# One round of units in four with samples on partitions, in a DLRM interaction kernel

## The chip, the cores and the metric

One core of one Trainium2 chip runs the kernel. The metric is device time in microseconds (us) of one execution. Before the change the median of three runs is 481.1 us (480.73 to 481.41).

## The reference

A batch of 1024 samples, 32 embedding tables with rows of 64 numbers, one 64x64 matrix for each of the 496 pairs of tables, and three dense layers behind it. All is fp32.

```python
II, JJ = np.triu_indices(32, k=1)                  # 496 pairs i < j
e = stack([tbl_f[ids[:, f]] for f in range(32)])   # [1024, 32, 64]
z = sum(e, axis=-1)                                # [1024, 32]
outer = einsum('bpd,pde,bpe->bp', e[:, II], kernels, e[:, JJ])
h = concat([z, outer, dense_ctx], axis=1)          # 32 + 496 + 16 columns
h = maximum(h @ W_top1 + b_top1, 0)                # 512
h = maximum(h @ W_top2 + b_top2, 0)                # 256
y = h @ W_top3
```

## The kernel before, in words

The batch is cut into 4 blocks of 256 samples (W). GpSimd gathers rows of two tables at a time (a *pair*; 16 pairs a block, 4 gathers a pair) into `x_nat`, with samples on partitions (L315). TensorE transposes a pair into PSUM (L430), and ScalarE copies it to `x2` (L342), where each column of 128 partitions holds the two tables' 64 numbers for one sample. VectorE also reduces each gathered pair for z (L385).

A *unit* is one `x2` pair against another: its matmuls multiply K matrices with `x2` of the first pair (L450 for partitions 0 to 63, L452 for 64 to 127). Two units make a *super*, 64 supers a block, 256 in all; a super's result fills one slot of `t_ps` (two PSUM banks of 512 columns, T_SLOTS = 3). VectorE multiplies it with `x2` of the second pair into `prod` (L404, or L400 for the inner units, for which ScalarE first copies half of `x2` to `x_other`, L350). That is the *product* of the super. What is left is a sum over 64 partitions for each column. TensorE does it with a matrix of ones: two supers are a *round*, and a round's four matmuls (L468) add into two rows of `z_ps` for each of four groups of 32 rows. Sixteen rounds fill `z_ps` (a *generation*, 8 in all); ScalarE then copies it to `z_sb` (L360). The sums of a block's embeddings go through `xt_ps` as well (L477, L355, L356). Layers 1 to 3 follow (L504, L511, L524, L535).

The order on each engine comes from one list, `plan`, built at compile time from assumed costs: a pair is due every 5 us, a unit counts 0.95, a round of sums 1.0. All engines walk it and take their part of each entry. Sums come in batches (`SUM_BATCHES` = 4, 3, 3, 3, 3 rounds), three units or more behind the last product that they need. Engines wait for each other by semaphores: TensorE's unit s for product s-3 (`s_prod`), VectorE's product for a free slot of `prod` (16 of them, `s_sum`), a pair's transposes for the copy of the pair before (`s_x2`), and GpSimd's gather for one of 8 slots of `x_nat`.

Of the kernel before, what the change touches and what calls it, by code (L numbers as in the profile page):

```python
# [92 lines left out]
def build(nc, ids, tables, kmat, dense_t, w1, b1, w2, b2, w3, out):  # L93
    fp32, i32 = mybir.dt.float32, mybir.dt.int32
    ALU = mybir.AluOpType
    RELU = mybir.ActivationFunctionType.Relu

    T_SLOTS = 3
    P_SLOTS = 16
    X_SLOTS = 16 // CHUNKS  # L100
# [6 lines left out]
    SUM_BATCHES = [4, 3, 3, 3, 3]  # L107
    assert sum(SUM_BATCHES) == ROUNDS_A_Z

    with ExitStack() as ctx:  # L110
# [13 lines left out]
        x_nat = sb("x_nat", [PART, X_SLOTS, CHUNKS, 2 * D])  # L124
# [29 lines left out]
        s_sum = sem("sum_rounds_done")  # L154
        s_xsum = sem("embedding_sums_done")
# [11 lines left out]
        ALL_ROUNDS = BLOCKS * ROUNDS  # L167
# [15 lines left out]
        now, units, rounds, pairs, others, batches, due, summed = 0.0, 0, 0, 0, 0, 0, 0, 0  # L183
        while units < ALL_S:
            if pairs < PAIRS and now >= FIRST + EVERY * (pairs + 1) and units >= (pairs // NF - 1) * S:
# [4 lines left out]
            elif pairs_needed(units) <= pairs:  # L190
# [7 lines left out]
                if units - SUM_LAG >= A_ROUND * (rounds + SUM_BATCHES[batches % len(SUM_BATCHES)]):  # L198
                    for _ in range(SUM_BATCHES[batches % len(SUM_BATCHES)]):
                        plan.append(("sum", rounds))  # L200
                        rounds += 1
                        now += ROUND
                    batches += 1
# [63 lines left out]
        def _(sp):  # L267
# [53 lines left out]
        def _(act):  # L321
# [13 lines left out]
            for what, n in plan:  # L335
                if what == "pair":
                    b, m = pair_m(n)
                    if b >= X_BLOCKS:

                        act.wait_ge(s_prod, (b - X_BLOCKS + 1) * S)  # L340
                    act.wait_ge(s_xt, n + 1)
                    nc.scalar.copy(x2_of(b)[:, m, :], xt_ps[:, 0:W]).then_inc(s_x2, 1)  # L342
                elif what == "other":
# [8 lines left out]
                elif what == "embedding sums":  # L352
                    act.wait_ge(s_const, 5)
# [16 lines left out]
        def _(dve):  # L370
# [5 lines left out]
            nc.vector.memset(z_sb[:, LAST_Z, :], 0.0).then_inc(s_const, 1)  # L376
            for what, s in plan:
                if what == "pair":
                    b, m = pair_m(s)
                    slot = s % X_SLOTS  # L380
                    if b > 1:
# [231 lines left out]
```

## Time and profile before

| | us |
|---|---|
| median of 3 runs | 481.1 |
| profiled execution | 480.71 |
| its span, first to last instruction | 478.9 |
| TensorE busy (matmul) | 443.6 |
| VectorE busy | 322.4 |
| GpSimd busy | 242.3 |
| ScalarE busy | 46.4 |

The granted TensorE clock is 0.996 of full speed over the span. The gathers end at 322 us; the units go on until about 423 us; the dense layers of the first half and the last three rounds of sums follow, and then the rest of the layers. A matmul of the program in fp32 shows as two instructions in the trace. In a timeline row an "x6" with one duration is a run of six instructions with no idle time between them.

### The profile page before, as it was taken

How to read it: one execution, taken by the hardware profiler on the slowest of the kernel's cores; microseconds unless marked ns; L12 is line 12 of the kernel's file. 1: busy time of each engine (PE TensorE's matmuls, PEld its weight loads, DVE VectorE, ACT ScalarE, POOL GpSimd, SP SyncE). 2: the span in 40 equal slices, each digit the busy share in tenths (PEclk: the TensorE clock that was granted, in tenths of full speed). 3: DMA queues.
4: the chain of work that ended last, by engine and by line, in shares of the span. 5: the costliest groups of instructions: out<-in, count | busy, mean ns of one | idle time of the engine just before them, and what ended most of it. 6: DMA issues, size and time to landing. Idle time of an engine off the chain costs nothing.

```text
span 478.9 us, 8131 instructions
## 1 busy us (share of the span) xinstructions
PE 443.6 (93%) x3328; PEld 255.9 (53%) x3328; DVE 322.4 (67%) x332; ACT 46.4 (10%) x104; POOL 242.3 (51%) x261
## 2 busy tenths in 40 slices
PE   0278999999999999999999999999999999999997
PEld 0154665646665556555656555665566556543432
DVE  1155888867887778787878878788768777831011
ACT  1101001110111011001111010010100000001101
POOL 6777777777777777777777777770000000000000
PEclk9998999999999999999999999999999999999999
DMA  4444453112223111111111111110000000000000
GB/s 159 115 126 146 117 156 85 27 28 51 70 49 92 29 28 27 29 26 29 27 27 29 26 29 27 27 29 2 1 0 1 1 1 1 2 0 0 1 0 0
DMA packets 12198, 19.42 MB, mean 41 GB/s; under 512 B 5089, under 2 KB 5217, under 8 KB 12162
## 3 DMA queue, kind: packets, MB, share of 16 engines
q0 software_dynamic: 8192, 8.40, 8.9%
q1 hardware_dynamic: 3682, 10.36, 6.7%
q8 instruction: 27, 0.44, 0.4%
q10 hardware_dynamic: 288, 0.13, 0.2%
q14 instruction: 9, 0.07, 0.1%
HBM read 18.88 MB, written 0.00 MB: 39 GB/s over the span
## 4 chain that ended last, share of the span: by engine, by line
PE 45%; POOL 39%; issue 13%; DMA 2%; DVE 0%; POOLq 0%
POOL x_nat L315 39%; PE t_ps L450 21%; PE z_ps L468 11%; PE t_ps L511 4%; PE t_ps L524 3%; PE t_ps L452 2%; PE xt_ps L511 2%; DMA x_nat<-in_tbl,ids_all 2%; PE xt_ps L430 1%; PE z_ps L511 1%; PE t_ps L504 0%; PE t_ps L535 0%; PE xt_ps L504 0%; DMA ids_all<-in_ids 0%; DVE k_sb L415 0%
## 5 line engine op out<-in xcount | busy, mean ns | idle before, releaser
L404 DVE TENSOR_TENSOR prod<-t_ps,x 128x1024 f32<-128x1024 f32 x240 | 278.6, 1215 | 73.3 <-PE t_ps L452 73.3
L315 POOL DMA_INDIRECT x_nat<-in_tbl,ids_all x256 | 241.8, 945 | 78.9 <-issue 76.8
L450 PE MATMUL t_ps<-x,k_sb 64*128 64x256 f32 x1024 | 254.7, 391 | 3.7 <-ACT x L342 1.9
L452 PE MATMUL t_ps<-x,k_sb 64*128 64x256 f32 x960 | 242.2, 394 | 0.0
L450 PEld LDWEIGHTS t_ps<-x,k_sb 64*128 64x128 f32 x1024 | 182.3, 189 | 57.7 <-issue 38.3
L452 PEld LDWEIGHTS t_ps<-x,k_sb 64*128 64x128 f32 x960 | 170.8, 189 | 0.0
L468 PE MATMUL z_ps<-prod,select 128*32 128x512 f32 x1024 | 118.2, 596 | 0.0
L468 PEld LDWEIGHTS z_ps<-prod,select 128*32 128x32 f32 x1024 | 29.2, 109 | 66.3 <-issue 45.7
L430 PE MATMUL xt_ps<-ident,x_nat 128*128 128x128 f32 x128 | 28.9, 309 | 27.3 <-DMA x_nat<-in_tbl,ids_all 23.7
L342 ACT COPY x<-xt_ps 128x256 f32<-128x256 f32 x64 | 23.8, 373 | 248.8 <-PE xt_ps L430 248.8
L430 PEld LDWEIGHTS xt_ps<-ident,x_nat 128*128 128x128 f32 x128 | 13.2, 145 | 61.9 <-DMA x_nat<-in_tbl,ids_all 31.9
L385 DVE TENSOR_REDUCE x_sums<-x_nat 128x4 f32<-128x256 f32 x64 | 26.2, 410 | 21.5 <-DMA x_nat<-in_tbl,ids_all 21.5
L415 DVE TENSOR_SCALAR k_sb<-t_ps,b_sb 128x512 f32<-128x512 f32 x5 | 3.8, 751 | 37.1 <-PE t_ps L511 20.8
L400 DVE TENSOR_TENSOR prod<-t_ps,x 128x1024 f32<-128x1024 f32 x16 | 19.5, 1219 | 12.2 <-PE t_ps L452 12.2
L511 PE MATMUL t_ps<-z_sb,w_sb 128*128 128x512 f32 x40 | 18.0, 597 | 0.0
L452 PE MATMUL t_ps<-x_other,k_sb 64*128 64x256 f32 x64 | 17.4, 392 | 0.0
L524 PE MATMUL t_ps<-k_sb,w_sb 128*128 128x512 f32 x32 | 14.2, 598 | 0.9 <-issue 0.9
L511 PEld LDWEIGHTS t_ps<-z_sb,w_sb 128*128 128x128 f32 x40 | 7.4, 190 | 10.1 <-issue 10.1
L360 ACT COPY z_sb<-z_ps 128x512 f32<-128x512 f32 x8 | 4.7, 585 | 80.8 <-PE z_ps L468 80.8
L452 PEld LDWEIGHTS t_ps<-x_other,k_sb 64*128 64x128 f32 x64 | 11.2, 187 | 0.0
L524 PEld LDWEIGHTS t_ps<-k_sb,w_sb 128*128 128x128 f32 x32 | 5.9, 190 | 9.2 <-issue 9.2
L350 ACT COPY x_other<-x 64x512 f32<-64x512 f32 x16 | 9.8, 616 | 0.3
(32 smaller groups left out, 41.8 us busy)
## 6 DMA issues: line engine op xcount, KB each, us to landing
k_sb<-in_kmat SPq DMA_DIRECT2D x16, 512.0 KB, 3.3
x_nat<-in_tbl,ids_all POOLq DMA_INDIRECT x256
w_sb<-in_w SPq DMA_DIRECT2D x4, 256.0 KB
w_sb<-in_w SPq DMA_DIRECT2D x1, 512.0 KB
w_sb<-in_w SPq DMA_DIRECT2D x2, 128.0 KB
z_sb<-in_dense_t SPq DMA_DIRECT2D x2, 64.0 KB, 4.1
ids_all<-in_ids ACTq DMA_DIRECT2D x1, 96.0 KB, 3.6
ids_all<-in_ids ACTq DMA_DIRECT2D x1, 32.0 KB, 1.7
```

Of the source, the lines that this page charges most:

```text
L315: nc.gpsimd.indirect_dma_start(x_nat[:, slot, c, D * r:D * r + D], None, tables[f], bass.IndirectOffsetOnAxis(ap=ids_all[:, at:at + 1], ax ...
L342: nc.scalar.copy(x2_of(b)[:, m, :], xt_ps[:, 0:W]).then_inc(s_x2, 1)
L350: nc.scalar.copy(x_other[D:PART, k % O_SLOTS, :, :], x2_of(b)[0:D, a + 1:a + 2 * SUB:2, :])\
L385: nc.vector.tensor_reduce(x_sums[:, b % 2, :, 2 * m:2 * m + 2], x_nat[:, slot, :, :].rearrange("p c (f d) -> p c f d", d=D), mybir.AxisLis ...
L400: nc.vector.tensor_tensor(dst, src, xj, ALU.mult).then_inc(s_prod, 1)
L404: last = nc.vector.tensor_tensor(dst[:, :, at:at + n, :], src[:, :, at:at + n, :], xj, ALU.mult)
L430: last = nc.tensor.transpose(xt_ps[:, c * PART:c * PART + PART], x_nat[:, slot, c, :], ident[:, :])
L450: nc.tensor.matmul(t_ps[:, s % T_SLOTS, j * W:j * W + W], k_sb[0:D, at], x2_of(b)[0:D, a, :], start=True, stop=True)
L452: last = nc.tensor.matmul(t_ps[:, s % T_SLOTS, HB + j * W:HB + j * W + W], k_sb[D:PART, at], second, start=True, stop=True)
L468: last = nc.tensor.matmul(z_ps[ROWS * c:ROWS * c + ROWS, :], selector(k), prod[:, s % P_SLOTS, c % 2 * HB:c % 2 * HB + HB], start=(k == 0) ...
L511: last = nc.tensor.matmul(bank(q + r), w1_sb[:, zt, (n + r) * PART:(n + r) * PART + PART], z_sb[:, zt, cols(h)], start=False, stop=(gen == ...
L524: last = nc.tensor.matmul(bank(q), w2_sb[:, k, n * PART:n * PART + PART], h1_sb[:, k, cols(h)], start=(k == 0), stop=(k == N1 - 1))
```

## The change

Eight of the 32 rounds of each block (`NAT_ROUNDS`), such whose four units share their first pair and have four consecutive second pairs, are computed the other way round: `x2` of the first pair is the stationary operand and 512 columns of K stream, so that samples lie on partitions in `t_ps`. A super of such a round holds 128 samples of all four units. VectorE multiplies by the gathered rows in `x_nat` as they are (into `prod_nat`, 2 slots), and ScalarE sums 64 columns at a time with an accumulating copy: 16 copies a super, each giving one column of `z_nat`. At the end of a generation TensorE transposes `z_nat` into `z_ps` by four matmuls with the identity ("nat sums"), added to what the other 12 rounds have left there. `x_nat` holds two whole blocks for that, and GpSimd's first gather of a block waits for the products of the block two before. `prod` shrinks from 16 slots to 8, sums come in batches of three rounds, and x leaves PSUM by VectorE in place of ScalarE.

```diff
+NAT_ROUNDS = [3, 6, 9, 11, 18, 21, 25, 28]
-    P_SLOTS = 16
-    X_SLOTS = 16 // CHUNKS
+    P_SLOTS = 8
+    NAT_SLOTS = 2
+    X_SLOTS = 8
-    SUM_BATCHES = [4, 3, 3, 3, 3]
+    NAT_LAG = 2
+    A_BATCH = 3
...
         while units < ALL_S:
+            while reduced < len(NAT_SUPERS) and NAT_SUPERS[reduced] + NAT_LAG < units:
+                plan.append(("reduce", NAT_SUPERS[reduced]))
+                reduced += 1
...
# GpSimd
+                if n % NF == 0 and b >= X_BLOCKS:
+                    pool.wait_ge(s_prod, (b - X_BLOCKS + 1) * S)
...
# ScalarE
-                if what == "pair":
-                    b, m = pair_m(n)
-                    if b >= X_BLOCKS:
-                        act.wait_ge(s_prod, (b - X_BLOCKS + 1) * S)
-                    act.wait_ge(s_xt, n + 1)
-                    nc.scalar.copy(x2_of(b)[:, m, :], xt_ps[:, 0:W]).then_inc(s_x2, 1)
+                elif what == "reduce":
+                    rnd, c = n // A_ROUND, n % A_ROUND
+                    gen, q = rnd // ROUNDS_A_Z, NAT_SUPERS.index(n)
+                    act.wait_ge(s_prod, n + 1)
+                    if gen >= 2:
+                        act.wait_ge(s_zps, gen - 1)
+                    for r in range(2):
+                        for k in range(2 * A_ROUND):
+                            for e in range(2):
+                                at = r * HB + k * PART + e * D
+                                row = ROWS * (2 * (k // SUB) + r) + 2 * (rnd % ROUNDS_A_Z) + e
+                                part = prod_nat[:, q % NAT_SLOTS, at:at + D]
+                                last = nc.scalar.activation(part, part, COPY,
+                                                            accum_out=z_nat[:, gen % 2, c, k % SUB, row:row + 1])
+                    last.then_inc(s_nat, 1)
...
# VectorE
                 if what == "pair":
+                    dve.wait_ge(s_xt, s + 1)
+                    nc.vector.tensor_copy(x2_of(b)[:, m, :], xt_ps[:, 0:W]).then_inc(s_x2, 1)
...
+                if s in NAT_SUPERS:
+                    q = NAT_SUPERS.index(s)
+                    if q >= NAT_SLOTS:
+                        dve.wait_ge(s_nat, q - NAT_SLOTS + 1)
+                    at = PART * round_units(s // A_ROUND % ROUNDS)[0][1]
+                    view = lambda t: t.rearrange("p (r e) -> p r e", r=2)
+                    xj = x_nat[:, b % X_BLOCKS, s % A_ROUND, at:at + HB].unsqueeze(1).broadcast_to([PART, 2, HB])
+                    nc.vector.tensor_tensor(view(prod_nat[:, q % NAT_SLOTS, :]), view(t_ps[:, s % T_SLOTS, :]), xj,
+                                            ALU.mult).then_inc(s_prod, 1)
+                    continue
...
# TensorE
+                if s in NAT_SUPERS:
+                    a = units[0][0]
+                    samples = slice(s % A_ROUND * PART, s % A_ROUND * PART + PART)
+                    k = s % S // A_ROUND * A_ROUND * SUB
+                    for r in range(2):
+                        rows = slice(D * r, D * r + D)
+                        last = nc.tensor.matmul(t_ps[:, s % T_SLOTS, HB * r:HB * r + HB], x2_of(b)[rows, a, samples],
+                                                k_sb[rows, k * PART:k * PART + HB], start=True, stop=True)
+                    last.then_inc(s_t, 1)
+                    return
...
+            def nat_sums(gen):
+                pe.wait_ge(s_nat, len([s for s in NAT_SUPERS if s // A_ROUND // ROUNDS_A_Z <= gen]))
+                for c in range(CHUNKS):
+                    for j in range(SUB):
+                        at = j * W + c * PART
+                        last = nc.tensor.matmul(z_ps[:, at:at + PART], z_nat[:, gen % 2, c, j, :], ident[:, :],
+                                                start=False, stop=True, skip_group_check=True)
+                last.then_inc(s_zps, 1)
```

Since all engines walk one plan, the change moves work on all of them. VectorE before, in block 0 from the product of super 17 to that of super 26 (L404 is a product, L385 the reduction of a gathered pair):

```order
L404 TENSOR_TENSOR prod<-t_ps,x 128x1024 [waits t_ready,sum_rounds_done] x3
L385 TENSOR_REDUCE x_sums<-x_nat 128x2x2 [waits gathered2]
L404 TENSOR_TENSOR prod<-t_ps,x 128x1024 [waits t_ready,sum_rounds_done] x3
L385 TENSOR_REDUCE x_sums<-x_nat 128x2x2 [waits gathered3]
L404 TENSOR_TENSOR prod<-t_ps,x 128x1024 [waits t_ready,sum_rounds_done] x4
```

And after, from the product of super 18 to that of super 25 (L450 is a product with samples on partitions, L466 one of the other kind, L429 the copy of x out of PSUM); supers 18 and 19 are round 9, supers 22 and 23 round 11:

```order
L450 TENSOR_TENSOR prod_nat<-t_ps,x_nat 128x1024 [waits nat_sums_done,t_ready]
L429 COPY x<-xt_ps 128x256 [waits x_transposed]
L434 TENSOR_REDUCE x_sums<-x_nat 128x2x2 [waits gathered1]
L450 TENSOR_TENSOR prod_nat<-t_ps,x_nat 128x1024 [waits nat_sums_done,t_ready]
L466 TENSOR_TENSOR prod<-t_ps,x 128x1024 [waits sum_rounds_done,t_ready] x2
L429 COPY x<-xt_ps 128x256 [waits x_transposed]
L434 TENSOR_REDUCE x_sums<-x_nat 128x2x2 [waits gathered2]
L450 TENSOR_TENSOR prod_nat<-t_ps,x_nat 128x1024 [waits nat_sums_done,t_ready] x2
L466 TENSOR_TENSOR prod<-t_ps,x 128x1024 [waits sum_rounds_done,t_ready] x2
L429 COPY x<-xt_ps 128x256 [waits x_transposed]
L434 TENSOR_REDUCE x_sums<-x_nat 128x2x2 [waits gathered3]
```

The copies of x stand between products now, and a product with samples on partitions waits for a reduction of ScalarE, with all later products behind it.

ScalarE before, from the first copy of x_other (L350) to the embedding sums of block 0 (L355, L356); L342 is the copy of x, L360 that of a generation's `z_ps`:

```order
L350 COPY x_other<-x 64x512 [waits x2_ready]
L342 COPY x<-xt_ps 128x256 [waits x_transposed] x5
L350 COPY x_other<-x 64x512 [waits x2_ready]
L342 COPY x<-xt_ps 128x256 [waits x_transposed] x6
L350 COPY x_other<-x 64x512 [waits t_ready,x2_ready]
L342 COPY x<-xt_ps 128x256 [waits x_transposed]
L360 COPY z_sb<-z_ps 128x2x256 [waits sum_rounds_done]
L342 COPY x<-xt_ps 128x256 [waits x_transposed] x2
L355 COPY z_sb<-xt_ps 32x256 [waits embedding_sums_transposed,constants_ready]
```

And after, in the same place, the reductions (L400) of supers 18, 19, 22 and 23, then the copy of x_other (L380) and that of `z_ps` (L406):

```order
L400 ACTIVATE prod_nat,z_nat<-prod_nat 128x64 [waits prod_ready]
L400 ACTIVATE prod_nat,z_nat<-prod_nat 128x64 x15
L400 ACTIVATE prod_nat,z_nat<-prod_nat 128x64 [waits prod_ready]
L400 ACTIVATE prod_nat,z_nat<-prod_nat 128x64 x15
L400 ACTIVATE prod_nat,z_nat<-prod_nat 128x64 [waits prod_ready]
L400 ACTIVATE prod_nat,z_nat<-prod_nat 128x64 x15
L400 ACTIVATE prod_nat,z_nat<-prod_nat 128x64 [waits prod_ready]
L400 ACTIVATE prod_nat,z_nat<-prod_nat 128x64 x15
L380 COPY x_other<-x 64x512 [waits t_ready,x2_ready]
L406 COPY z_sb<-z_ps 128x2x256 [waits z_ps_complete]
```

The copies of x are gone from ScalarE's queue, and 16 reductions for each super with samples on partitions have come in, ahead of copies that TensorE waits for.

TensorE after, at the end of generation 0: the last two rounds of a batch of sums (L542) and the new matmuls (L553), then the transposes of a pair (L492):

```order
L542 MATMUL z_ps<-prod,select 32x512 [waits prod_ready]
L542 MATMUL z_ps<-prod,select 32x512 x3
L542 MATMUL z_ps<-prod,select 32x512 [waits prod_ready]
L542 MATMUL z_ps<-prod,select 32x512 x3
L553 MATMUL z_ps<-ident,z_nat 128x128 [waits nat_sums_done]
L553 MATMUL z_ps<-ident,z_nat 128x128 x3
L492 MATMUL xt_ps<-ident,x_nat 128x128 [waits x2_ready,gathered6]
```

The new matmuls stand right behind the sums, where before the transposes came next.

## Rows read from the trace of the kernel before

**Rows 1.** The page: busy time of each engine, and the chain by engine.

```profile
PE 443.6 (93%) x3328; PEld 255.9 (53%) x3328; DVE 322.4 (67%) x332; ACT 46.4 (10%) x104; POOL 242.3 (51%) x261
...
PE 45%; POOL 39%; issue 13%; DMA 2%; DVE 0%; POOLq 0%
```

**Rows 2.** VectorE's timeline: start us, us, operation, xcount, idle before and its releaser.

```profile
366.87 6.88 DVE L404 TENSOR_TENSOR prod<-t_ps,x 128x1024 f32<-128x1024 f32 x6 [1.78 <-PE t_ps L452]
375.53 6.88 DVE L404 TENSOR_TENSOR prod<-t_ps,x 128x1024 f32<-128x1024 f32 x6 [1.78 <-PE t_ps L452]
384.19 1.23 DVE L400 TENSOR_TENSOR prod<-t_ps,x 128x1024 f32<-128x1024 f32 x1 [1.78 <-PE t_ps L452]
385.33 8.00 DVE L404 TENSOR_TENSOR prod<-t_ps,x 128x1024 f32<-128x1024 f32 x7
395.97 6.88 DVE L404 TENSOR_TENSOR prod<-t_ps,x 128x1024 f32<-128x1024 f32 x6 [2.64 <-PE t_ps L452]
```

**Rows 3.** TensorE's timeline: a batch of three rounds and the super behind it.

```profile
362.91 2.78 PE L468 MATMUL z_ps<-prod,select 128*32 128x512 f32 x24
365.62 0.48 PE L450 MATMUL t_ps<-x,k_sb 64*128 64x256 f32 x1
...
365.94 0.38 PE L450 MATMUL t_ps<-x,k_sb 64*128 64x256 f32 x1
...
366.16 0.38 PE L450 MATMUL t_ps<-x,k_sb 64*128 64x256 f32 x1
```

**Rows 4.** The chain that ended last: start us, us, what.

```profile
431.49 1.06 PE t_ps L504 x4
```

**Rows 5.** TensorE: transposes of a pair and the next unit; then line L430.

```profile
303.80 0.44 PE L430 MATMUL xt_ps<-ident,x_nat 128*128 128x128 f32 x2 [0.44 <-DMA x_nat<-in_tbl,ids_all]
304.17 0.48 PE L450 MATMUL t_ps<-x,k_sb 64*128 64x256 f32 x1
...
L430 PE MATMUL xt_ps<-ident,x_nat x128: 272/327/475, 9.2 to 327.3; 128*128 128x128 f32 x128
```

**Rows 6.** VectorE's timeline: a pair's reduction between products.

```profile
305.39 0.41 DVE L385 TENSOR_REDUCE x_sums<-x_nat 128x4 f32<-128x256 f32 x1
305.71 2.34 DVE L404 TENSOR_TENSOR prod<-t_ps,x 128x1024 f32<-128x1024 f32 x2
```

**Rows 7.** VectorE, line L415: ns min/median/max, first and last start.

```profile
L415 DVE TENSOR_SCALAR k_sb<-t_ps,b_sb x5: 750/751/751, 431.6 to 473.7; 128x512 f32<-128x512 f32 x5
```

**Rows 8.** ScalarE: copies by line, then copies in sequence in its timeline.

```profile
L342 ACT COPY x<-xt_ps x64: 372/372/380, 9.9 to 327.7; 128x256 f32<-128x256 f32 x64
...
L360 ACT COPY z_sb<-z_ps x8: 585/585/585, 84.7 to 442.4; 128x512 f32<-128x512 f32 x8
...
L350 ACT COPY x_other<-x x16: 610/617/618, 20.2 to 383.7; 64x512 f32<-64x512 f32 x16
...
336.81 0.36 ACT L355 COPY z_sb<-xt_ps 32x256 f32<-32x256 f32 x1
337.18 0.36 ACT L356 COPY z_sb<-xt_ps 32x256 f32<-32x256 f32 x1
337.45 1.13 ACT L350 COPY x_other<-x 64x512 f32<-64x512 f32 x2
```

**Rows 9.** VectorE's timeline: its waits for a gather after 70 us.

```profile
74.61 0.42 DVE L385 TENSOR_REDUCE x_sums<-x_nat 128x4 f32<-128x256 f32 x1 [0.50 <-DMA x_nat<-in_tbl,ids_all]
...
84.10 0.42 DVE L385 TENSOR_REDUCE x_sums<-x_nat 128x4 f32<-128x256 f32 x1 [0.64 <-DMA x_nat<-in_tbl,ids_all]
...
248.83 0.42 DVE L385 TENSOR_REDUCE x_sums<-x_nat 128x4 f32<-128x256 f32 x1 [1.85 <-DMA x_nat<-in_tbl,ids_all]
...
299.28 0.42 DVE L385 TENSOR_REDUCE x_sums<-x_nat 128x4 f32<-128x256 f32 x1 [1.55 <-DMA x_nat<-in_tbl,ids_all]
...
308.89 0.42 DVE L385 TENSOR_REDUCE x_sums<-x_nat 128x4 f32<-128x256 f32 x1 [0.83 <-DMA x_nat<-in_tbl,ids_all]
```

**Rows 10.** First gathers of blocks 2 and 3; ScalarE's last z_ps copies of blocks 0, 1.

```profile
162.73 0.94 POOL L315 DMA_INDIRECT x_nat<-in_tbl,ids_all  x1 [0.30 <-issue]
242.63 0.94 POOL L315 DMA_INDIRECT x_nat<-in_tbl,ids_all  x1 [0.30 <-issue]
...
134.66 0.58 ACT L360 COPY z_sb<-z_ps 128x512 f32<-128x512 f32 x1 [4.30 <-PE z_ps L468]
235.71 0.58 ACT L360 COPY z_sb<-z_ps 128x512 f32<-128x512 f32 x1 [5.36 <-PE z_ps L468]
```

More of the change, by code:

```diff
@@ L77, in z_row, with round_units @@
     return rnd // ROUNDS_A_Z * SUB + j, ROWS * c + 2 * (rnd % ROUNDS_A_Z)
+def round_units(rnd):
+    return SUPERS[A_ROUND * rnd] + SUPERS[A_ROUND * rnd + 1]
+for _rnd in NAT_ROUNDS:
+    _units = round_units(_rnd)
+    assert all(unit == (_units[0][0], _units[0][1] + k) for k, unit in enumerate(_units))
 def runs(ms):
@@ L166, in build @@
         ALL_S = BLOCKS * S
-        ALL_ROUNDS = BLOCKS * ROUNDS
+        ALL_GENS = BLOCKS * GENS
+        T_ROUNDS = [g for g in range(BLOCKS * ROUNDS) if g % ROUNDS not in NAT_ROUNDS]
+        BATCHES = []
+        for gen in range(ALL_GENS):
+            here = [g for g in T_ROUNDS if g // ROUNDS_A_Z == gen]
+            BATCHES += [here[k:k + A_BATCH] for k in range(0, len(here), A_BATCH)]
+        T_SUPERS = [s for s in range(BLOCKS * S) if s // A_ROUND % ROUNDS not in NAT_ROUNDS]
+        NAT_SUPERS = [s for s in range(BLOCKS * S) if s // A_ROUND % ROUNDS in NAT_ROUNDS]
         ALL_INNER = [s for s in range(ALL_S) if SUPERS[s % S][0][1] is None]
@@ L182, in build, with sum_batch @@
         plan = []
-        now, units, rounds, pairs, others, batches, due, summed = 0.0, 0, 0, 0, 0, 0, 0, 0
+        now, units, pairs, others, batches, due, summed, reduced = 0.0, 0, 0, 0, 0, 0, 0, 0
+        def sum_batch():
+            nonlocal now, batches
+            for g in BATCHES[batches]:
+                plan.append(("sum", g))
+                now += ROUND
+            gen = BATCHES[batches][-1] // ROUNDS_A_Z
+            batches += 1
+            if batches == len(BATCHES) or BATCHES[batches][0] // ROUNDS_A_Z > gen:
+                plan.append(("nat sums", gen))
         while units < ALL_S:
+            while reduced < len(NAT_SUPERS) and NAT_SUPERS[reduced] + NAT_LAG < units:
+                plan.append(("reduce", NAT_SUPERS[reduced]))
+                reduced += 1
             if pairs < PAIRS and now >= FIRST + EVERY * (pairs + 1) and units >= (pairs // NF - 1) * S:
@@ L197, in build @@
                 now += UNIT
[L198 to L203, printed above, removed]
+                if batches < len(BATCHES) and units - SUM_LAG >= A_ROUND * (BATCHES[batches][-1] + 1):
+                    sum_batch()
                     if summed < due:
@@ L211, in build @@
         plan.append(("layer 1", 0))
-        while rounds < ALL_ROUNDS:
-            plan.append(("sum", rounds))
-            rounds += 1
+        while batches < len(BATCHES):
+            sum_batch()
+        assert reduced == len(NAT_SUPERS) and summed == BLOCKS
         z_order = []
         for what, n in plan:
-            if what == "sum" and n % ROUNDS_A_Z == ROUNDS_A_Z - 1:
-                z_order.append((n // ROUNDS, n % ROUNDS // ROUNDS_A_Z))
+            if what == "nat sums":
+                z_order.append((n // GENS, n % GENS))
             elif what == "embedding sums":
@@ L356, in _ @@
                     nc.scalar.copy(z_sb[D:D + F, LAST_Z, block_cols(n)], xt_ps[0:F, 0:W]).then_inc(s_zout, 1)
-                elif what == "sum" and n % ROUNDS_A_Z == ROUNDS_A_Z - 1:
-                    b, gen = n // ROUNDS, n % ROUNDS // ROUNDS_A_Z
-                    act.wait_ge(s_sum, n + 1)
+                elif what == "reduce":
[13 more added lines that the diff above has]
+                    last.then_inc(s_nat, 1)
+                elif what == "nat sums":
+                    b, gen = n // GENS, n % GENS
+                    act.wait_ge(s_zps, n + 1)
                     nc.scalar.copy(z_sb[:, gen * SUB:gen * SUB + SUB, block_cols(b)],
@@ L429, in pair @@
                 for c in range(CHUNKS):
-                    last = nc.tensor.transpose(xt_ps[:, c * PART:c * PART + PART], x_nat[:, slot, c, :], ident[:, :])
+                    last = nc.tensor.transpose(xt_ps[:, c * PART:c * PART + PART],
+                                               x_nat[:, b % X_BLOCKS, c, 2 * D * m:2 * D * m + 2 * D], ident[:, :])
                 last.then_inc(s_xt, 1)
@@ L550, in _ @@
                     sum_round(n)
+                elif what == "nat sums":
+                    nat_sums(n)
                 elif what == "embedding sums":
```

43 lines of the change are left out of this document (25 added, 18 removed).

## The prediction

> **What bounds the kernel now.** I read the busy shares first, then the chain that ended last, then VectorE's timeline in a stretch without gathers, and from there TensorE's and ScalarE's rows at the same places. TensorE is busy for 443.6 us of 478.9 and VectorE for 322.4 [rows 1], and the chain puts 39% on GpSimd's gathers [rows 1]; both mislead. After 330 us no gather is left, and the rhythm there is one loop through both engines [rows 2]: VectorE makes six products in 6.88 us (1.22 for the first, 1.13 for each later one), stands idle for 1.78 us, and starts again 8.66 us after the last start. A group of eight products between batches takes 1.23 + 8.00 us less an overlap of 0.09, so 9.14, and the idle time is the same beforehand. The idle time belongs to the batch of sums: three rounds hold TensorE from 362.91 to 365.62 (2.71 us, 0.90 a round), and the first product comes 1.25 us after TensorE is back at a unit [rows 3, 2]. T_SLOTS = 3 lets VectorE bridge only three products of that. So a product costs 1.13 us, and each batch costs a gap: 1.78 + 0.09 = 1.87 us for three rounds, 2.64 + 0.09 = 2.73 for four [rows 2]. TensorE alone would need 6 x 0.86 + 2.71 = 7.87 us of the 8.66, where 0.86 is a super's four pairs of matmuls, which start 0.215 apart (365.94, 366.16) [rows 3]. What TensorE saves counts only if it shortens a gap or removes one.
>
> **The change part by part.** Sums are made against the profiled execution, 480.71 us (span 478.9); the median of the runs shown is 481.1, so 0.4 is added at the end.
>
> *Sums of 32 rounds removed.* 96 of 128 rounds are left, in batches of three: eight products between batches instead of six. Before, 8 batches of four and 31 of three stand inside the loop; after, 31 of three. The products stay 256 at 1.13. So the loop loses eight gaps of 2.73: **-21.8 us**. The work taken from TensorE, 32 x 0.90 = 28.9 us, is more than that.
>
> *Units with samples on partitions.* Two matmuls of 512 columns per row half replace four of 256: the same columns, and VectorE's product has the same 128x1024 shape. I take 0. The new product's second operand is read with another pattern; the nearest row is L400, whose operand pattern differs from L404's too and which costs 1.23 against 1.22 [rows 2]: bounds -0.5 to +0.6 over 64.
>
> *Eight times "nat sums" on TensorE.* Four fp32 matmuls of 128 columns, each run as two passes as all fp32 ones here (the batch of three rounds, 12 matmuls in the program, is x24 in the trace [rows 3]). Eight instructions that each load 128x128 weights. Nearest: two transposes of 128x128 hold TensorE from 303.80 to the next unit at 304.17, 0.19 each [rows 5], so 1.5 us a time. Below: 2.71/24 = 0.11 each, 0.9 us [rows 3]; above: L504, 1.06/4 = 0.27, 2.1 us [rows 4]. They follow a batch of sums, so they lengthen a gap; the last one lies in the tail, where layer 2 waits behind it. 8 x 1.5 = **+12.0** (7.2 to 17).
>
> *x leaves PSUM by VectorE.* The removed ScalarE copies lay in idle time. The added ones lie between products, so it depends on where. In the order of before, of the transposed pairs 7 to 63, 27 stand right behind a batch, 15 between the last four products before one, 15 elsewhere; in that of after 21, 15, 21. Right behind a batch a pair lengthens the gap by its transposes, 303.80 to 304.17, 0.38 [rows 5], and VectorE's part fits the gap. Between the last four products it falls in what would be idle. Its wait for the transposes is met, since TensorE runs up to three supers ahead. Elsewhere VectorE pays: the reduce alone 0.32 (305.39 to 305.71) [rows 6], with the copy 0.32 + c. No row has the copy on VectorE. The reduce over as many elements bounds it below, 0.32; the eviction of 512 columns at 0.75 less 256 columns at 1.05 ns (from 1.22 and 0.41 us for 1024 and 256 elements) above, 0.48 [rows 6, 7]. I take 0.37, ScalarE's own duration for it [rows 8], nearer to the reduce. Before: 27 x 0.38 + 15 x 0.32 = 15.1; after: 21 x 0.38 + 21 x 0.69 = 22.5. **+7.4** (6.4 to 9.7).
>
> *Gathers.* VectorE's five waits for a gather after 70 us are 0.50, 0.64, 1.85, 1.55 and 0.83 us, 5.4 in all [rows 9]. The order of after reaches a pair with up to 15 more units issued, so most go; part of them lay in gaps: **-3** (0 to -5.4). GpSimd's new wait, for all products of a block two before, costs nothing: block 2's gathers start at 162.7 and block 3's at 242.6, and the blocks they wait for left z_ps at 134.7 and 235.7 [rows 10]. Behind that wait only gathers queue; if block 1 came 10 us later, each microsecond beyond 7 would move them.
>
> *ScalarE's 1024 accumulating copies.* Each product of the new kind is reduced by 16 copies of 64 elements, and VectorE may not write product n+2 of that kind before reduction n is done: a new wait; queued behind it on VectorE are all later products and x copies, and TensorE waits for those as soon as its three t_ps slots are full. No row has such a copy. ScalarE's copies cost 372 ns for 256 columns and 585 for 512, both out of PSUM, so 0.83 ns an element; from SBUF 617 for 512, so 192 fixed, and 245 ns for 64 elements [rows 8]. Spaced: the second of two SBUF copies starts 1.13 - 0.62 = 0.51 after the first, an overlap of 0.10; two PSUM copies at 336.81 and 337.18 hardly overlap [rows 8]. Writing the sum costs from nothing to a whole second instruction (192 ns). So one reduction step t is between 0.145 and 0.435 us. I take 0.23: the overlapping copy (0.145) and a second instruction that overlaps as well (0.09); the row of two SBUF copies in sequence is the nearest in kind.
> The Trainium skill (Advanced Engine Details and Errata, "The Read-Write Bubble") says that memory latency is exposed between instructions of ScalarE and advises tiles of 512 or more, and that speaks against 64-element copies. The row of two copies agrees only in part, since they overlap by 0.10. By the rule without overlap t would be 0.245 before any cost of writing the sum, and 0.335 with the second instruction; the second rival below has its time.
> Where it binds: rounds 9 and 11 are only two apart. Counted from the end of product 18, which stands before a gap, product 23 would start after 1.78 + 1.22 + 3 x 1.13 = 6.4 us, 6.8 with a pair's transposes in the gap. It needs the 32 steps of products 18 and 19: 0.25 + 32t = 7.6 at t = 0.23, late by 0.8; where a pair stands in between less, so 2.1 over four blocks. In block 3 the copy of x_other behind round 28 comes late by 0.7. **+2.8** (0 to +65).
>
> *No cost:* the constants (TensorE's first transposes start at 9.2 us, behind a gather [rows 5]), y in k_sb, the wait for all of a round's K. The transposed embedding sums are ready for ScalarE about 8 us behind the products whose reductions stand ahead of them in its queue (32t = 7.4). prod keeps 8 slots, four rounds: the product of the last super before a batch now needs the batch's first sum, which TensorE ends 0.17 + 0.86 + 0.90 = 1.9 us after VectorE frees that super's t_ps slot, and VectorE reaches it after two other products, 2.27: hidden, by little.
>
> Sum: -21.8 + 12.0 + 7.4 - 3.0 + 2.8 = -2.6, so 478.1, and 478.5 against the median.
>
> **The rivals.**
> *ScalarE becomes the bound (slower).* From product 6 to product 23 of a block lie 16 products, two gaps and about two pairs on VectorE: 16 x 1.13 + 3.7 + 1.4 = 23.2 us. ScalarE must in that time do six reductions and a copy of x_other: 96t + 0.9. From t = 0.245 on the waits cost what the change gains (about 5 us). At t = 0.29, halfway between 0.245 and 0.335, they are 5.5 us a block there and 1.5 more at round 28 and its copy: 4 x 7 = 28 in place of 2.8, so 504 us. At 0.335 every reduction from round 3 on runs late, some 16 a block: 540. For it: no row shows a cheap reduction, and the write of a sum is unpriced. Against it: two copies do overlap, and ScalarE has 46 us of work in 479 now.
> *TensorE's time counts in full.* If gaps shrink because TensorE reaches units earlier, the 28.9 us count, and the copy falls in idle time: 480.7 - 28.9 + 12 = 464. For it: 93% busy; against it: [rows 2] show VectorE without a pause within a group.
> *Everything but ScalarE at its dear end:* nat sums at 2.1 and the copy at 0.48, no gather regained: -21.8 + 17 + 9.7 + 2.8 = +7.7, 488.
>
> **How the numbers follow.** A difference under 0.2% (1 us) can't be told from none. Forecast, 470 to 484: 0.52, of which 0.36 below 480.1, 0.10 within 0.2%, 0.06 above. ScalarE as the bound: 0.31, slower. TensorE's time in full: 0.10, faster. The dear end: 0.07, slower. Faster 0.46, same 0.10, slower 0.44. The range leaves out the best of the third case and t above 0.29: 466 to 508.
>
> **What would show it.** After 345 us, eight products between gaps of 1.8 us and a period of 10.9; a gap of about 3.3 with the nat sums. ScalarE's reductions of one product in 3.7 us; if 4.6 or more, VectorE's first wait at product 19 or 23 of each block names ScalarE as its releaser. Wrong at the root: gaps between products in other places than behind sums, or products of the new kind not at 1.13.

## The result, and the profile after

| | before | after |
|---|---|---|
| median of 20 runs, us | 480.72 (480.59 to 481.53) | 482.68 (480.46 to 484.77) |
| profiled execution (span), us | 480.71 (478.9) | 481.61 (479.8) |
| mean granted clock, profiled | 0.996 | 0.993 |

The ratio is 1.0036, with a 95% interval of 1.0020 to 1.0052: the change makes the kernel slower by 0.36%, where a gain of 0.5% was forecast. It also spreads the runs over 4.3 us, where before they spread over 0.9. The profiled execution is one of the quicker ones of after.

The page of after, busy times and the chain that ended last, to be held against [rows 1]:

```profile
PE 427.9 (89%) x2880; PEld 232.5 (48%) x2880; DVE 346.5 (72%) x397; ACT 269.9 (56%) x2088; POOL 242.3 (50%) x261
PE 54%; ACT 19%; DVE 11%; issue 10%; POOL 5%; DMA 1%; DVEq 0%; ACTq 0%; POOLq 0%
```

TensorE is busy for 15.7 us less, and ScalarE, which was on no chain before, holds 19% of this one. VectorE's timeline behind the last gather answers to [rows 2] (start, duration, and in brackets the idle time ahead of the row and what ended it):

```profile
379.88 1.23 DVE L466 TENSOR_TENSOR prod<-t_ps,x 128x1024 f32<-128x1024 f32 x1 [0.15 <-PE z_ps L542]
383.66 1.23 DVE L462 TENSOR_TENSOR prod<-t_ps,x 128x1024 f32<-128x1024 f32 x1 [2.55 <-PE t_ps L525]
...
394.50 1.22 DVE L450 TENSOR_TENSOR prod_nat<-t_ps,x_nat 128x1024 f32<-128x1024 f32 x1 [1.70 <-PE t_ps L511]
395.64 6.87 DVE L466 TENSOR_TENSOR prod<-t_ps,x 128x1024 f32<-128x1024 f32 x6
402.43 1.22 DVE L450 TENSOR_TENSOR prod_nat<-t_ps,x_nat 128x1024 f32<-128x1024 f32 x1
405.34 1.23 DVE L450 TENSOR_TENSOR prod_nat<-t_ps,x_nat 128x1024 f32<-128x1024 f32 x1 [1.70 <-PE t_ps L511]
```

From 394.50 to 405.34 stand eight products at 1.13 and one gap of 1.70: the period of 10.84 that was forecast (10.9). Where the nat sums stand the gap is 2.55. So here the loop is what it was said to be. A little earlier it is not, in VectorE's rows of rounds 9 and 11 of block 3:

```profile
357.57 2.35 DVE L466 TENSOR_TENSOR prod<-t_ps,x 128x1024 f32<-128x1024 f32 x2
360.21 1.23 DVE L450 TENSOR_TENSOR prod_nat<-t_ps,x_nat 128x1024 f32<-128x1024 f32 x1 [0.28 <-ACT prod_nat L400]
364.02 1.22 DVE L450 TENSOR_TENSOR prod_nat<-t_ps,x_nat 128x1024 f32<-128x1024 f32 x1 [2.59 <-ACT prod_nat L400]
365.16 4.61 DVE L466 TENSOR_TENSOR prod<-t_ps,x 128x1024 f32<-128x1024 f32 x4
371.29 1.23 DVE L466 TENSOR_TENSOR prod<-t_ps,x 128x1024 f32<-128x1024 f32 x1 [1.52 <-PE z_ps L542]
```

The waits for ScalarE, from the views of waits of VectorE and of TensorE (total, times, longest):

```profile
DVE prod_nat L450 <- ACT prod_nat L400: 6.1, 5, 2.6
PE t_ps L523 <- ACT x_other L380: 4.6, 3, 2.0
```

And the stretch of the rows above in windows of 3 us (length, then busy time and number of instructions of PE, PEld, DVE, ACT, POOL, then the granted clock and the DMA share), with three of TensorE's rows from it:

```profile
361.00:364.00 3.00, 1.34 (x10) 0.76 (x8) 0.43 (x1) 3.00 (x27) 0.00 (x0) 1.00 0.00 0
364.00:367.00 3.00, 1.61 (x12) 1.27 (x14) 2.98 (x3) 3.00 (x27) 0.00 (x0) 1.00 0.00 0
367.00:370.00 3.00, 3.00 (x19) 2.12 (x19) 2.77 (x3) 3.00 (x27) 0.00 (x0) 0.50 0.01 3
370.00:373.00 3.00, 3.00 (x26) 0.69 (x21) 1.23 (x1) 2.17 (x15) 0.00 (x0) 0.93 0.00 0
```

```profile
365.39 0.45 PE L523 MATMUL t_ps<-x,k_sb 64*128 64x256 f32 x1 [2.68 <-DVE prod_nat L450]
...
367.04 0.63 PE L523 MATMUL t_ps<-x,k_sb 64*128 64x256 f32 x1
...
367.47 0.63 PE L523 MATMUL t_ps<-x,k_sb 64*128 64x256 f32 x1
```

While VectorE waited for ScalarE, TensorE had no free slot of `t_ps` and stood still for about half of the first two windows, the last time for 2.68 us. Then the clock fell to 0.50, the lower of its two levels (1.2 GHz), in the window behind the one in which the work came back. The pairs of matmuls of a unit start 0.43 us apart there (367.04, 367.47) in place of 0.215, and the wait for `z_ps`, 0.15 to 0.20 elsewhere, becomes 1.52. The same follows the wait for x_other ahead of the last super, in TensorE's timeline:

```profile
420.79 0.45 PE L523 MATMUL t_ps<-x,k_sb 64*128 64x256 f32 x1 [2.05 <-ACT x_other L380]
...
422.68 1.06 PE L588 MATMUL xt_ps<-z_sb,w_sb 64*128 64x512 f32 x1
```

L588 is the first matmul of layer 1. It takes 0.59 us at full clock (second experiment, at 418.38). The kernel before has it at the end of its units, too, in its own line L504:

```profile
423.40 0.59 PE L504 MATMUL xt_ps<-z_sb,w_sb 64*128 64x512 f32 x1
```

So layer 1 starts 1.6 us earlier in after (421.82 against 423.40), and yet has its first eight L595 done at the same time as before, 427.9.

### The profile page after: what moved, and what is told of

Its sections match the earlier page's. It is cut to its first block, busy times and chain, and to the rows that moved or that the text cites. A ratio compares the mean times of both kernels' runs of the same rounds, so it can differ in the third digit from the quotient of the medians.

```text
span 479.8 us, 9307 instructions
## 1 busy us (share of the span) xinstructions
PE 427.9 (89%) x2880; PEld 232.5 (48%) x2880; DVE 346.5 (72%) x397; ACT 269.9 (56%) x2088; POOL 242.3 (50%) x261
## 4 chain that ended last, share of the span: by engine, by line
PE 54%; ACT 19%; DVE 11%; issue 10%; POOL 5%; DMA 1%; DVEq 0%; ACTq 0%; POOLq 0%
PE t_ps L523 18%; ACT prod_nat L400 18%; PE z_ps L542 14%; DVE prod L466 6%; PE t_ps L511 5%; POOL x_nat L352 5%; PE t_ps L595 4%; DVE prod_nat L450 4%; PE t_ps L608 3%; PE xt_ps L492 2%; PE z_ps L553 2%; PE xt_ps L595 2%; PE t_ps L525 2%; DVE x_sums L434 1%; DVE x L429 1%
## 5 line engine op out<-in xcount | busy, mean ns | idle before, releaser
L400 ACT ACTIVATE prod_nat<-prod_nat 128x64 f32<-128x64 f32 x1024 | 244.7, 241 | 73.4 <-DVE prod_nat L450 73.3
L466 DVE TENSOR_TENSOR prod<-t_ps,x 128x1024 f32<-128x1024 f32 x176 | 206.2, 1216 | 18.4 <-PE t_ps L525 15.9
L523 PE MATMUL t_ps<-x,k_sb 64*128 64x256 f32 x768 | 197.2, 394 | 20.1 <-DVE prod_nat L450 7.6
L400 ACT ACTIVATION_READ_ACCUMULATOR prod_nat<-prod_nat 128x1 f32 x1024 | 191.5, 187 | 0.0
L525 PE MATMUL t_ps<-x,k_sb 64*128 64x256 f32 x704 | 182.0, 395 | 0.0
L523 PEld LDWEIGHTS t_ps<-x,k_sb 64*128 64x128 f32 x768 | 137.9, 190 | 71.0 <-issue 59.9
L525 PEld LDWEIGHTS t_ps<-x,k_sb 64*128 64x128 f32 x704 | 126.3, 190 | 0.0
L450 DVE TENSOR_TENSOR prod_nat<-t_ps,x_nat 128x1024 f32<-128x1024 f32 x64 | 76.8, 1218 | 17.4 <-PE t_ps L511 11.3
L542 PE MATMUL z_ps<-prod,select 128*32 128x512 f32 x768 | 89.3, 598 | 0.0
L511 PE MATMUL t_ps<-k_sb,x 64*128 64x512 f32 x256 | 67.8, 619 | 3.9 <-DVE prod L466 1.9
L429 DVE COPY x<-xt_ps 128x256 f32<-128x256 f32 x64 | 26.8, 419 | 38.9 <-PE xt_ps L492 38.9
L492 PE MATMUL xt_ps<-ident,x_nat 128*128 128x128 f32 x128 | 28.7, 307 | 23.6 <-DMA x_nat<-in_tbl,ids_all 20.3
L542 PEld LDWEIGHTS z_ps<-prod,select 128*32 128x32 f32 x768 | 21.7, 110 | 55.1 <-issue 38.2
L406 ACT COPY z_sb<-z_ps 128x512 f32<-128x512 f32 x8 | 4.7, 585 | 69.0 <-PE z_ps L553 69.0
L492 PEld LDWEIGHTS xt_ps<-ident,x_nat 128*128 128x128 f32 x128 | 13.5, 145 | 53.2 <-issue 39.1
L511 PEld LDWEIGHTS t_ps<-k_sb,x 64*128 64x128 f32 x256 | 21.9, 185 | 24.8 <-issue 22.4
L462 DVE TENSOR_TENSOR prod<-t_ps,x 128x1024 f32<-128x1024 f32 x16 | 19.5, 1222 | 6.0 <-PE t_ps L525 5.7
L380 ACT COPY x_other<-x 64x512 f32<-64x512 f32 x16 | 9.6, 615 | 16.2 <-DVE x L429 16.0
```

The costliest lines, as they stand in the source:

```text
L400: last = nc.scalar.activation(part, part, COPY, accum_out=z_nat[:, gen % 2, c, k % SUB, row:row + 1])
L429: nc.vector.tensor_copy(x2_of(b)[:, m, :], xt_ps[:, 0:W]).then_inc(s_x2, 1)
L450: nc.vector.tensor_tensor(view(prod_nat[:, q % NAT_SLOTS, :]), view(t_ps[:, s % T_SLOTS, :]), xj, ALU.mult).then_inc(s_prod, 1)
L466: last = nc.vector.tensor_tensor(dst[:, :, at:at + n, :], src[:, :, at:at + n, :], xj, ALU.mult)
L492: last = nc.tensor.transpose(xt_ps[:, c * PART:c * PART + PART], x_nat[:, b % X_BLOCKS, c, 2 * D * m:2 * D * m + 2 * D], ident[:, :])
L511: last = nc.tensor.matmul(t_ps[:, s % T_SLOTS, HB * r:HB * r + HB], x2_of(b)[rows, a, samples], k_sb[rows, k * PART:k * PART + HB], start= ...
```

## The experiments

Theory 1: the loop gains what the forecast's sum said, and waits for ScalarE with the half clock behind them eat it. Rival: these waits lie beside other work, and the gain never was there (x copies on VectorE, pairs that come late). Each ratio is to runs of the kernel before on the same chip, whose medians lie between 480.6 and 481.0 us. Where two experiments are subtracted below, their medians are taken as they stand.

**1. Half of the reductions left out** (every second row of z_nat stays zero).

```diff
-                            for e in range(2):
+                            for e in range(1):
```

> The changed kernel with eight of the 16 accumulating copies of each reduction left out (every second row of z_nat stays zero, so half of those pair columns are missing from the output). A reduction then takes about 1.9 us in place of 3.8. Theory 1 (the gain of the loop is eaten by waits for ScalarE: 6.1 us on VectorE for prod_nat, 4.6 us on TensorE for x_other, and half-clock stretches right after them): both waits vanish, 471 to 474 us. Rival (the waits lie beside other work, the gain was never there because x now leaves PSUM on VectorE and pairs come late): nothing changes, 481 to 483. If the spread from run to run comes from the clock drops behind these waits, it falls from 4.3 us to about 1.

Measured: 469.8 us, ratio 0.978 (0.976 to 0.979); no wait of VectorE or TensorE for a reduction or for x_other is left. ScalarE's time is the cause, since nothing else was changed. The runs spread over 2.0 us, where about 1 was expected.

**2. The copy of x_other earlier in ScalarE's queue.**

```diff
-    OTHER_LEAD = 3
+    OTHER_LEAD = 7
```

> The changed kernel with the copy of x_other issued seven units ahead of its super in place of three, so that it stands before the reductions in ScalarE's queue. Theory 1: TensorE's waits for x_other (4.6 us over three blocks, 2.05 of them at super 255) vanish, and with the last one the half clock in the stretch of layer 1 (some 1.6 us): 477 to 479.5; VectorE's waits for prod_nat (6.1) stay. Rival: 482 to 483.

Measured: 479.14 us (476.86 to 481.04), ratio 0.996 (0.994 to 0.998). The waits for x_other are gone, VectorE's 6.1 us are as in after. So about 3.5 us belong to x_other, with a wide margin: these runs, too, spread over 4.2 us and several mean clocks.

**3. The rounds spread evenly.**

```diff
-NAT_ROUNDS = [3, 6, 9, 11, 18, 21, 25, 28]
+NAT_ROUNDS = [2, 6, 10, 13, 18, 22, 26, 29]
```

> The changed kernel with the eight rounds spread evenly: 2, 6, 10, 13, 18, 22, 26, 29 in place of 3, 6, 9, 11, 18, 21, 25, 28; the least distance between two is three rounds (13 after 10) in place of two. Theory 1: VectorE's waits for prod_nat (6.1 us) and the half clock after them go, some of x_other's waits stay or move: 475 to 478. Rival: 482 to 483.

Measured: 470.12 us (469.75 to 470.14), ratio 0.977 (0.976 to 0.978): twice the expected gain. ScalarE does the same work (its 1024 copies take 244.8 us), yet neither engine waits for a reduction or for x_other, and the clock is 1.000. The spread is 0.4 us.

**4. A third slot of prod_nat.**

```diff
-    NAT_SLOTS = 2
+    NAT_SLOTS = 3
```

> The changed kernel with three slots of prod_nat in place of two: VectorE's product n+3 of the new kind waits for reduction n. Same work on ScalarE. Theory 1: VectorE's waits for prod_nat go, those of TensorE for x_other stay: 475.5 to 479. Rival: 482 to 483.

Measured: 473.38 us (472.59 to 475.14), ratio 0.985 (0.984 to 0.987), better than expected. Taken from 482.68, the slot gives 9.3 us for 6.1 of waits. VectorE's rows of products 19 and 29 of block 3 in this kernel show what comes behind the waits:

```profile
353.37 1.23 DVE L450 TENSOR_TENSOR prod_nat<-t_ps,x_nat 128x1024 f32<-128x1024 f32 x1 [2.03 <-PE t_ps L511]
...
366.48 5.75 DVE L466 TENSOR_TENSOR prod<-t_ps,x 128x1024 f32<-128x1024 f32 x5 [1.47 <-PE t_ps L525]
```

From the one to the other after took 17.54 us (356.43 to 373.97), this kernel 13.11. Of the 4.4 between them 2.9 are the waits, 1.4 the longer wait for `z_ps` at half clock. With the 3.5 of x_other the 9.3 make 12.8, and the even rounds gained 12.6: the two add up, within the spread of experiment 2.

**5. One part alone: the kernel before with x leaving PSUM by VectorE.**

```diff
# ScalarE
-                    nc.scalar.copy(x2_of(b)[:, m, :], xt_ps[:, 0:W]).then_inc(s_x2, 1)
# VectorE, ahead of the pair's reduction
+                    nc.vector.tensor_copy(x2_of(b)[:, m, :], xt_ps[:, 0:W]).then_inc(s_x2, 1)
```

> The kernel before with one part of the change alone: x leaves PSUM by VectorE in place of ScalarE. By the loop (a copy costs 0.33 us where a pair stands neither right behind a batch of sums nor between the last four products ahead of one, 15 pairs in the order of before): +5, so 485 to 487. Rival (the copy lies in VectorE's idle time everywhere, TensorE's work sets the pace): 480.5 to 481.5.

Measured: 484.52 us, ratio 1.0076 (1.0062 to 1.0090): 3.9 us slower, a little under the 5 that the loop gave, and clear of noise.

**6. The waits kept, TensorE busy in them.** In after, matmuls that add zeros to `z_ps` stand ahead of four units:

```diff
+                for _ in range({90: 4, 154: 1, 218: 4, 255: 4}.get(s, 0)):
+                    nc.tensor.matmul(z_ps[0:SEL0, 0:W], select[:, 0:SEL0], k_sb[:, 0:W],
+                                     start=False, stop=False, skip_group_check=True)
```

> The changed kernel with its waits for ScalarE kept, and TensorE busy in them: ahead of units 90, 218 and 255 four matmuls of 256 columns with zero weights add zeros to z_ps, one ahead of unit 154, in places where TensorE stood idle for 0.7 to 2.7 us. In the executions of the changed kernel the mean granted clock takes steps (0.996, 0.993, 0.989, 0.986) and the time goes with them, some 1.2 us a step. If half-clock stretches behind the idle places make both, the clock is 1.0 or 0.996 here, the spread falls from 4.3 to about 1.5 us and the median from 482.7 to 479 to 480.5. Rival (the clock only goes with the time and doesn't make it; the waits alone cost what was lost): 482.5 or more, since the added matmuls cost too.

Measured: 478.73 us (478.68 to 479.05), ratio 0.996 (0.995 to 0.997). More work for TensorE, and 4 us less. The view of waits still has the 6.1 us on VectorE; the windows at the same place, and TensorE's row of the added matmuls:

```profile
362.00:365.00 3.00, 2.95 (x16) 1.54 (x16) 0.51 (x1) 3.00 (x27) 0.00 (x0) 1.00 0.00 0
365.00:368.00 3.00, 2.16 (x17) 1.52 (x16) 3.00 (x4) 3.00 (x27) 0.00 (x0) 1.00 0.01 3
368.00:371.00 3.00, 3.00 (x30) 1.38 (x32) 2.85 (x3) 3.00 (x27) 0.00 (x0) 1.00 0.02 5
```

```profile
363.11 1.91 PE L499 MATMUL z_ps<-k_sb,select 128*30 128x256 f32 x8
```

The clock stays at full speed. So of the 12.6 us some 4 are the clock, and the other 8 to 9 are left for the waits themselves. The clock also makes the spread, which falls to 0.4 us. The 20 runs of after, by their mean clock: 0.996, six runs, median 480.7; 0.993, three, 481.7; 0.989, seven, 483.3; 0.986, four, 484.5. The profiled one, at 0.993, loses its clock at two places, the two shown above; from one level to the next the time rises by 1 to 1.6 us.

**7. The even rounds with the copy of x back on ScalarE** (experiment 5's edit the other way).

> The even rounds of the third experiment (470.1 us), with the copy of x out of PSUM back on ScalarE. Theory 1's loop: from the 12th pair on no unit needs a pair until eight units later, so a copy that waits behind a reduction of 3.8 us delays nothing, and VectorE gains 0.33 us at some 15 pairs: 464 to 467. Rival (copies behind reductions delay TensorE's next transposes and ScalarE becomes the bound): 470 to 476.

Measured: 475.32 us, ratio 0.989 (0.987 to 0.990), 5.2 slower than experiment 3: the expectation failed. The inner supers (L462 of the third, L466 of this kernel on VectorE) mark the places. Super 3 starts at 30.75 us there and 30.77 here, super 15 at 53.11 and 57.72, super 35 at 84.67 and 90.57. From then on the distance stays between 4.7 and 6.6 us, to 412.66 and 417.96 at super 255. So block 0 loses 5.9 us, where pairs are needed by the very next units and a copy behind a reduction holds TensorE up. ScalarE makes this copy only at 42.59, at the end of two products' reductions, and behind the wait for it the clock falls here, too (ScalarE's row and TensorE's, then the window):

```profile
42.59 0.36 ACT L378 COPY x<-xt_ps 128x256 f32<-128x256 f32 x1
...
43.04 0.76 PE L527 MATMUL t_ps<-x,k_sb 64*128 64x256 f32 x1 [3.51 <-issue]
```

```profile
42.00:45.00 3.00, 1.96 (x10) 1.75 (x12) 0.00 (x0) 0.94 (x7) 2.39 (x3) 0.50 0.20 40
```

Up to 47.44 ten pairs of matmuls start 0.43 us apart in place of 0.215, so some 2 of the 5.9 us are half clock; all four runs have a mean clock of 0.993, where experiment 3 has 1.000. The three later blocks, which should have gained, give nothing back. Alone in the kernel before, the copy on VectorE costs 3.9 us; with reductions on ScalarE, VectorE is the better place for it.

**8 to 11. Smaller batches of sums**, which the loop's gaps call for. On the even rounds, A_BATCH = 2; the same with ScalarE copying x in blocks 1 to 3; A_BATCH = 1 with either; and in the kernel before `SUM_BATCHES = [2] * 8`.

> The even rounds with sums in batches of two rounds in place of three: six batches a generation in place of four. By the loop (VectorE never stops inside a group; a batch of n rounds costs a gap of 0.86n - 0.71, from 1.87 at three and 2.73 at four, so 1.01 at two): 8 x (4 x 1.87 - 6 x 1.01) = 11.4 less, so 458.5 to 461. Rival (TensorE's work sets the pace, or every change between units and sums costs a fixed time): 469 to 473.

> Even rounds, batches of two, and the copies of x shared: VectorE makes those of block 0 (16 pairs, of which units need the first twelve within three units), ScalarE those of the three later blocks. With all copies on ScalarE the products of block 0 ran 13.6 us later at product 32 and 9 us of that came back afterwards. If block 0 alone made that version slow, this one gains 7 to 9 us on the 460.5 of batches of two: 451 to 454. Rival (a copy behind a reduction of 3.8 us costs in every block): 460 to 466.

> Even rounds with each round of sums by itself, copies of x on VectorE. By the gap formula a batch of one costs VectorE 0.15 us, twelve of them 1.8 a generation in place of 6.1: 34 us less, more than TensorE has to give: outside its start it is idle for only some 10 us in the version with batches of two. So TensorE becomes the bound: 450 to 457. Rival (a change between units and sums costs TensorE a fixed time, and there are twice as many): 460 to 466.

> Each round of sums by itself and the copies shared as in the first of this group. If TensorE is the bound once gaps are gone, it is no faster than the better of the two others by more than 2 us: 448 to 455.

> The kernel before with sums in batches of two rounds and nothing else changed. By the gap formula eight batches of two cost 8.1 us a generation in place of 10.2: 17 less, 464, if VectorE's loop alone decides; TensorE, idle for some 13 us outside its start, would end it at about 468. So 464 to 470. Rival (TensorE's time counts in full before): 479 to 482.

| | us | ratio to before (95%) |
|---|---|---|
| batches of two | 460.50 (458.42 to 460.98) | 0.957 (0.955 to 0.959) |
| and the copies shared | 459.70 (457.46 to 459.78) | 0.954 (0.952 to 0.956) |
| batches of one | 463.40 (462.86 to 464.41) | 0.964 (0.963 to 0.965) |
| and the copies shared | 463.52 (463.13 to 464.96) | 0.964 (0.963 to 0.966) |
| before, batches of two | 474.57 (474.50 to 474.74) | 0.987 (0.985 to 0.988) |

Batches of two come out as the gaps said. One wait of VectorE for ScalarE is back, of 2.3 us at 263.30. VectorE's rows have a period of 7.73 us with six products and a gap of 0.85, or 0.94 as the formula counts it, with the overlap of 0.09 (forecast 1.01):

```profile
379.40 1.23 DVE L450 TENSOR_TENSOR prod_nat<-t_ps,x_nat 128x1024 f32<-128x1024 f32 x1 [0.84 <-PE t_ps L511]
380.54 5.74 DVE L466 TENSOR_TENSOR prod<-t_ps,x 128x1024 f32<-128x1024 f32 x5
387.13 1.22 DVE L466 TENSOR_TENSOR prod<-t_ps,x 128x1024 f32<-128x1024 f32 x1 [0.85 <-PE t_ps L525]
```

Batches of one lose, and both their expectations failed; the time lies where the rival of the first had it. The gap is 0.56, or 0.65 with the overlap, where the formula had 0.15. TensorE, the bound now, pays for the change between units and sums. In its rows below it is 2.92 us from one lone round to the next, of which two supers are 1.72, so a round costs 1.20 where it was 0.90 [rows 3]. Eight supers and three such rounds make 10.48, and that is VectorE's period for eight products there (372.26 to 382.74). TensorE's rows, of which the view's end cuts the last short:

```profile
380.57 1.06 PE L542 MATMUL z_ps<-prod,select 128*32 128x512 f32 x8
381.57 1.13 PE L511 MATMUL t_ps<-k_sb,x 64*128 64x512 f32 x4
...
383.49 0.64 PE L542 MATMUL z_ps<-prod,select 128*32 128x512 f32 x4
```

Sharing the copies gains nothing that can be told (0.8 us, the ranges overlap). Its expectation rested on a miscount: 13.6 us late and 9 regained, where experiment 7's rows say 5.9 and nothing. What takes the place of VectorE's 0.33 us a pair in the later blocks is not settled. A candidate is TensorE's transposes, which wait for the copy of the pair before: ahead of them TensorE is idle for 4.8 us in 7 places of experiment 7 without a releaser that the profile names, and in none of the third. In the kernel before, batches of two give 6 us in place of 17. Behind the gathers the period is 5.54 us for four products, as forecast (VectorE's row; the next such row starts at 379.53):

```profile
373.99 4.62 DVE L404 TENSOR_TENSOR prod<-t_ps,x 128x1024 f32<-128x1024 f32 x4 [0.92 <-PE t_ps L452]
```

But while gathers last the distance to before doesn't grow: inner super 35 starts at 83.62 against 86.17 us, 99 at 185.01 against 186.80, 163 at 285.96 against 287.94, and 227, after them, at 379.53 against 384.19. TensorE's transposes wait for a gather at 15 pairs, 24.6 us in all, much as before (15 pairs, 23.7 us). The expectation had left the gathers out.

The fastest version is 4.6% below before, and batches of two without the new rounds are only 1.3% below. With batches of two the new rounds are worth 3.0% (0.957 against 0.987), on their own, spread evenly, 2.3%. That what they take from TensorE counts for more where the gaps are small is one reading; no run separates it from the gathers.

## Why the prediction was wrong

Step by step:

- *Eight gaps removed, -21.8*: right in the rows behind the last gather. The gaps are 1.70 with three rounds and the period 10.84.
- *Units with samples on partitions, 0*: right, both kinds of product follow each other at 1.13.
- *Nat sums, +12.0*: too high. One set holds TensorE from 442.26 to 443.25, 0.99 us, and lengthens a gap by 2.55 - 1.70 = 0.85. Eight make 6.8, just under the lower bound of 7.2.

```profile
442.26 1.16 PE L553 MATMUL z_ps<-ident,z_nat 128*128 128x128 f32 x8
443.25 3.17 PE L608 MATMUL t_ps<-k_sb,w_sb 128*128 128x512 f32 x7
```

- *x copy, +7.4*: its price was near; the 7.4 as a whole no run measures, and in the order of before experiment 6 found 3.9 of 5. From the copy's start to that of the reduction behind it 0.33 us pass, where 0.37 was taken (VectorE of after):

```profile
345.75 0.41 DVE L429 COPY x<-xt_ps 128x256 f32<-128x256 f32 x1
346.08 0.41 DVE L434 TENSOR_REDUCE x_sums<-x_nat 128x4 f32<-128x256 f32 x1
```

- *Gathers, -3*: no wait of VectorE for a gather is left after 70 us, as forecast. What that was worth no run shows.
- *P_SLOTS, nothing, "hidden, by little"*: VectorE does wait there, five times. Four waits are 0.15 to 0.20 us, the fifth is the 1.52 at half clock, 2.2 in all.
- *ScalarE, +2.8*: **this is the step that failed.** The waits for ScalarE cost 12.6 us (482.68 less the 470.12 without such waits); experiment 1, which leaves the rounds where they are, gives 12.9. The price of a reduction step was right. ScalarE's timeline:

```profile
345.10 0.24 ACT L400 ACTIVATE prod_nat<-prod_nat 128x64 f32<-128x64 f32 x1
345.24 0.18 ACT L400 ACTIVATION_READ_ACCUMULATOR prod_nat<-prod_nat 128x1 f32 x1
345.33 0.24 ACT L400 ACTIVATE prod_nat<-prod_nat 128x64 f32<-128x64 f32 x1
```

There is a second instruction for the sum. Both overlap, and a step takes 0.238 us (16 steps in 3.81), where 0.23 was taken. Without any overlap it would be 0.24 + 0.18 = 0.42; the forecast's 0.335 for that case had let the second instruction overlap. The Trainium skill (Advanced Engine Details and Errata, "The Read-Write Bubble") says that the memory bus is not pipelined between instructions; this trace does not agree, since the second starts at 345.24, before the first, of 0.24 us from 345.10, has ended.

What failed is the length of the waits, for which three things were missing. First, the sum let ScalarE start on product 18 as soon as that product was done. Product 18 of block 3 ends at 354.4 us, but ScalarE is then still on the reductions of round 6, which began at 347.65, and on the copies of the embedding sums behind them:

```profile
355.42 0.36 ACT L385 COPY z_sb<-xt_ps 32x256 f32<-32x256 f32 x1
355.79 0.36 ACT L386 COPY z_sb<-xt_ps 32x256 f32<-32x256 f32 x1
356.17 0.26 ACT L400 ACTIVATE prod_nat<-prod_nat 128x64 f32<-128x64 f32 x1
```

So ScalarE starts on product 18 only at 356.17, 1.8 us late, and the wait at product 23 is 2.59, not 0.8. The rival's sum over a whole stretch had these reductions, the forecast's had not. Second, x_other was counted late once, by 0.7; it was late in three blocks, by 4.6. Third, no term had what an idle TensorE costs afterwards: some 4 us of half clock. The Trainium skill (TensorE: Matmul & The Clock Gate, "What's actually happening") says that the clock is throttled by default and that activity releases it; experiment 6 agrees, with the waits unchanged and the clock at 1.00.

Without ScalarE's waits the sum of the forecast is -5.4; with the nat sums at 6.8 and the copy at 0.33 it is -11.4, so 469.3 of 480.7. Experiment 3 has 470.1. Part of that closeness is luck: experiment 3 has its pairs in other places, and 2.7 us of waits for `z_ps` that the sum does not have.

The first rival named the right engine, but not the size either. At the measured step its own sum gives 4 x (96 x 0.238 + 0.9 - 23.2) = 2.2 us, no more than the forecast, and its break-even of 0.245 was too high: at 0.238 the waits already cost more than the change gains. What its sum did say is that ScalarE needs 23.7 us in a stretch of 23.2 and so has no room; small errors then become waits.

## What to carry to other kernels

When work is moved to an idle engine, don't compare its share of the span (56% here) but what it must do between the nearest two places where others wait for it, everything in its queue included; spreading the same work evenly was worth 12.6 us here. A wait that leaves TensorE idle can cost more than its length, since the clock may fall behind it, as it did here behind 2.68, 2.05 and 3.51 us; runs that spread over several levels of granted clock were a sign of such places. And where a fast engine waits at batches that another engine does in one go, the size of the batch is a knob of its own: the gap grew with the batch, until, with batches of one, the change between two kinds of matmul became the cost.

## What had not been expected of the hardware

- An accumulating copy of 64 elements is two instructions, 0.24 and 0.18 to 0.19 us long, which overlap with each other and with the next: 0.238 us a step.
- The same program ran at mean clocks of 0.996, 0.993, 0.989 or 0.986 from execution to execution, and its time followed, 480.7 to 484.5 us. Added matmuls in the idle places held the clock at 1.000 and made it faster by 4 us.
- A lone round of sums costs TensorE 1.20 us between units, in a batch of three 0.90.
